# Ten of 32 weight casts moved to ScalarE, a rope turn read from PSUM, and a new order on every engine, in a latent-attention block with a gate

**Trace summary.** One profiled execution on the slowest core, in us unless ns is written; L12 is line 12 of the kernel. 1 busy time (PEld: TensorE's weight loads), 2 busy tenths in 40 slices (PEclk: granted clock), 3 DMA queues, 4 the chain that ended last, 5 costly groups with the idle time before them and its releaser, 6 DMA issues.

```text
span 145.2 us, 3459 instructions; the slowest of 8 cores (142.8 to 145.2 us)
## 1 busy us (share of the span) xinstructions
PE 135.5 (93%) x1220; PEld 118.6 (82%) x1220; DVE 121.2 (83%) x284; ACT 95.4 (66%) x253; POOL 89.2 (61%) x95
## 2 busy tenths in 40 slices
PE   7889789999899999999996999999999999999991
PEld 7779679999779899899884978788888987588891
DVE  0373689999997999999999799899979999895852
ACT  4135434559899899999975668659585787453520
POOL 4004756388849810599991076667759778699940
PEclk9999999999999999999999999999999999999999
DMA  5999999995999990000001985545264808070002
GB/s 147 173 314 313 326 299 324 360 305 187 288 309 320 300 326 27 0 5 0 2 7 59 305 223 212 181 185 181 108 163 203 257 34 271 29 284 0 0 5 72
DMA packets 6385, 25.78 MB, mean 178 GB/s; under 512 B 736, under 2 KB 1248, under 8 KB 4832
## 3 DMA queue, kind: packets, MB, share of 16 engines
q1 hardware_dynamic: 6368, 25.56, 55.5%
HBM read 25.30 MB, written 0.26 MB: 176 GB/s over the span
## 4 chain that ended last, share of the span: by engine, by line
PE 55%; DMA 16%; POOL 11%; DVE 8%; SPq 3%; issue 3%; ACT 2%; POOLq 0%; DVEq 0%; ACTq 0%
DMA wo_raw<-wo_t 9%; DMA sm_long<-wqa_t 7%; PE ps_t L570 5%; POOL x_t L1151 4%; POOL x_t L1148 3%; PE ps_y L452 3%; PE ps_y L454 3%; PE ps_y L453 3%; PE ps_long L605 2%; PE ps_gap L511 2%; PE ps_long L452 2%; PE ps_gap L519 2%; PE ps_long L454 2%; PE ps_long L453 2%; PE ps_short L452 2%
## 5 line engine op out<-in xcount | busy, mean ns | idle before, releaser
L1141 POOL TENSOR_TENSOR wo_lo<-wo_raw,wo_hi 128x512 fp32r<-128x512 f32 x11 | 14.5, 1323 | 10.5 <-DVE wo_hi L934 10.5
L908 DVE TENSOR_TENSOR pt_lo_long<-ps_t,pt_hi_long 128x512 f16<-128x512 f32 (+3 forms) x32 | 17.3, 580 | 0.8 <-ACT pt_hi_long L766 0.8
L766 ACT CAST pt_hi_long<-ps_t 128x512 f16<-128x512 f32 (+3 forms) x32 | 14.8, 510 | 3.4 <-PE ps_t L570 3.1
L755 ACT ACTIVATE p_long<-sm_long,row_min 128x1024 f32<-128x1024 f32 (+3 forms) x16 | 16.0, 1000 | 0.8 <-DVE row_min L893 0.8
L893 DVE CUSTOM_DVE_ANT_0 sm_long<-ps_long,causal 128x1024 f32<-128x1024 f32 (+3 forms) x16 | 16.2, 1014 | 0.2
L570 PE MATMUL ps_t<-ident,p_long 128*128 128x128 f32 x104 | 14.7, 276 | 0.7 <-DVE pt_lo_short L908 0.7
L775 ACT ACTIVATE o_row<-ps_pv,row_rcp 128x64 f32<-128x64 f32 x32 | 9.1, 318 | 6.7 <-PE ps_pv L593 3.8
L1119 POOL CAST b_hi<-pack 128x512 fp32r<-128x512 f32 x8 | 5.3, 668 | 12.9 <-DMA pack<-q_pack 11.1
L570 PEld LDWEIGHTS ps_t<-ident,p_long 128*128 128x128 f32 x104 | 11.7, 141 | 1.9 <-DVE pt_lo_short L908 1.2
L452 PE MATMUL ps_long<-k_hi,q_hi 128*128 128x512 f32 (+2 forms) x32 | 12.5, 390 | 0.0
L746 ACT COPY o_t<-ps_pv 64x128 f32<-64x128 f32 x32 | 8.3, 260 | 5.8 <-PE ps_pv L525 5.3
(11 more groups left out here) (277 smaller groups left out, 475.2 us busy)
## 6 DMA issues: line engine op xcount, KB each, us to landing
wo_raw<-wo_t SPq DMA_DIRECT2D x8, 1024.0 KB, 5.8
pack<-q_pack SPq DMA_DIRECT2D x8, 768.0 KB, 11.0
wv<-x SPq DMA_DIRECT2D x4, 256.0 KB, 6.2
wo_raw<-x SPq DMA_DIRECT2D x4, 256.0 KB, 12.6
x_t<-x_cols SPq DMA_DIRECT2D x4, 256.0 KB, 11.1
wo_raw<-w_scale SPq DMA_DIRECT2D x1, 1024.0 KB, 10.3
wo_raw<-w_zero SPq DMA_DIRECT2D x1, 1024.0 KB, 12.9
x_t<-w_int SPq DMA_DIRECT2D x1, 1024.0 KB, 14.0
```

Of the source, the lines that this page charges most:

```text
L755: act.activation(probs[:, 0:width], masked[:, 0:width], ACT.Exp, scale=-1.0, bias=row_min[:, u:u + 1], accum_out=row_sum[:, u:u + 1]).then ...
L766: act.copy(hi[:, c * BANK:c * BANK + width], ps_t[k % 2][:, 0:width]).then_inc(pt_hi, 1)
L908: dve.tensor_tensor(lo[:, cols], ps_t[k % 2][:, 0:width], hi[:, cols], ALU.subtract).then_inc(pt_done, 1)
L1141: pool.tensor_tensor(w_lo, w, f32(w_hi), ALU.subtract).then_inc(wo_done, 1)
```

**Starting point.**

- median of 3 runs: 149.65 us (146.44, 149.65, 161.22)
- the profiled execution: 146.98 us
- its span, slowest core: 145.2 us (cores 142.8 to 145.2)
- granted TensorE clock: 0.997 to 1.000 of full
- TensorE matmul busy: 135.5 us (93%)
- VectorE busy: 121.2 us (83%)
- ScalarE busy: 95.4 us (66%)
- GpSimd busy: 89.2 us (61%)
- load of the query weights (sm_long<-wqa_t): issued at 4.76 us, 10.26 us long in the chain of waits; the product with it starts at 15.16 us
- copy of a quad's queries (L712) on ScalarE: 0.59 us

**Computes.**

```python
x = L0_attn_x                                    # 1 x 1024 x 512
xn = _layernorm(x, axis=-1)
# attention over latents: 32 heads, 128 columns without and 64 with rope
q = _rms_norm(xn @ wq_a.T, q_norm_w) @ wq_b.T    # wq_a 192 x 512
q_pe = _apply_rope(q[..., 128:], cos, sin)
kv = xn @ wkv_a.T                                # 64 latents + 64 rope columns
k_pe = _apply_rope(kv[..., 64:], cos, sin)
kv_up = _rms_norm(kv[..., :64], kv_norm_w) @ wkv_b.T
scores = (q_nope . k_nope + q_pe . k_pe) * scale # causal
out = softmax(scores) @ v
s = out @ wo.T                                   # wo 512 x 4096
# gate: 4-bit weights, dequantised by group
g = _silu(xn @ (((W_q - zeros) * scales) * scale2 * mask).T + bias)
return x + s * g
```

**Patch.** ScalarE rounds the output weights of the ten even heads from 12 to 30, and VectorE keeps the other 22; GpSimd waits for the one or the other. For the five quads that VectorE turns, ScalarE copies only the 64 latent columns of each head out of PSUM, and VectorE reads the rope columns from PSUM itself, so that the bank is free only after that. The lists of all engines are in a new order: the tables and the query weights (`load_own_tables`, `load_query_weights`) are loaded ahead of the first pack and the key rope table, the own rows ahead of x(2), and the steps of the own rows come earlier. TensorE has 11 warm-up products for 8, five idle transposes after the first rows, and no longer the four after `queries(0)`.

```diff
+ACT_HEADS = range(12, NH, 2)
...
         elif kind == "w":
             eng.wait_ge(qw_done, j + 1)
+        elif kind == "q" and j in POOL_ROWS:
+            eng.wait_ge(qp_taken, j + 1)
         elif kind == "q":
-            eng.wait_ge(qp_taken, j + 1)
+            eng.wait_ge(turn_ready, 2 * rows_before(j) + 2)
...
+
+    def query_bank(j):
+        return bank_of("q", j)[:, :].rearrange("p (h c) -> p h c", h=QUAD)
...
-        load_key_weights(); load_x(0); load_x(1); load_x(2); load_x(3); load_own(); load_pack(0); load_key_rope(0)
-        load_query_weights(); load_own_tables(); load_pack(1); load_pack(2); load_x(4); load_x_t(4); load_x(5); load_pack(3)
-        load_own_mask(); load_x_t(5); load_x_t(6); load_x(6); load_x(7); load_x_t(7); load_pack(4); load_key_rope(1)
-        load_pack(5); load_pack(6); load_gate_tables(); load_gate_zeros(); load_gate_weights(); load_gate_mask(); load_pack(7)
-        load_wv(0); load_wo(0); load_gate_rows(); load_wv(1); load_wo(1); load_wo(2); load_wv(2); load_wo(3); load_wv(3)
-        load_wo(4); load_wo(5); load_wo(6); load_wo(7); store(0); store(1); stored()
+        load_key_weights(); load_x(0); load_x(1); load_own(); load_x(2); load_x(3); load_own_tables(); load_query_weights()
+        load_key_rope(0); load_pack(0); load_pack(1); load_pack(2); load_pack(3); load_x_t(4); load_x(4); load_own_mask()
+        load_x(5); load_x_t(5); load_x_t(6); load_x(6); load_x(7); load_x_t(7); load_pack(4); load_key_rope(1); load_pack(5)
+        load_gate_tables(); load_pack(6); load_gate_zeros(); load_gate_weights(); load_gate_mask(); load_pack(7); load_wv(0)
+        load_wo(0); load_wv(1); load_wo(1); load_wv(2); load_wo(2); load_wo(3); load_gate_rows(); load_wo(4); load_wo(5)
+        load_wv(3); load_wo(6); load_wo(7); store(0); store(1); stored()
...
-        warm_up(8); key_weight_means(); row_transposes(0); key_product(0); row_transposes(1); row_transposes(2)
-        row_transposes(3); key_product(1); key_product(2); key_product(3); own_transposes(); query_weights(0); own_products()
-        keep_warm(6, 1); query_latent_transposes(); query_weights(1); queries(0); keep_warm(4, 0); query_weights(2); queries(1)
-        key_product(4); query_transposes(0); queries(2); key_transposes(0); query_transposes(1); query_weights(3)
...
+        warm_up(11); key_weight_means(); row_transposes(0); keep_warm(5, 0); row_transposes(1); key_product(0)
+        row_transposes(2); own_transposes(); row_transposes(3); key_product(1); key_product(2); key_product(3); own_products()
+        query_weights(0); keep_warm(6, 1); query_latent_transposes(); query_weights(1); queries(0); query_weights(2)
+        queries(1); query_transposes(0); key_transposes(0); queries(2); query_transposes(1); key_product(4); query_weights(3)
+        scores(0); query_transposes(2); key_product(5); key_product(6); queries(3); scores(1); key_product(7)
+        prob_transposes(0); scores(2); prob_transposes(1); query_transposes(3); query_weights(4); scores(3)
...
                 act.wait_ge(qt_ready, j - 1)
-            act.copy(q_row[j % 2][:, :, :], bank_of("q", j)[:, :].rearrange("p (h c) -> p h c", h=QUAD)).then_inc(qp_taken, 1)
+            width = HW if j in POOL_ROWS else KL
+            act.copy(q_row[j % 2][:, :, 0:width], query_bank(j)[:, :, 0:width]).then_inc(qp_taken, 1)
...
+        def round_output_weights(head):
+            q = head // QUAD
+            act.wait_ge(wo_in[q % 2], 16 * (q // 2 + 1))
+
+            act.wait_ge(y_ready, head_before(head) + 1)
+            act.copy(wo_parts(head)[0], wo_raw[q % 2][:, head % QUAD, :]).then_inc(wo_hi_act, 1)
...
-        root_loaded(); rows_taken(0); rows_taken(1); rows_taken(2); own_deviations(); rows_taken(3); key_rope_columns(0)
-        own_taken(); key_squares(0); key_scales(0); query_norm_squares(); query_weights_taken(0); query_latents_taken()
...
+        root_loaded(); rows_taken(0); own_deviations(); rows_taken(1); rows_taken(2); own_taken(); rows_taken(3)
+        key_squares(0); query_norm_squares(); key_rope_columns(0); query_weights_taken(0); query_latents_taken(); key_scales(0)
...
+        softmax_exp(24); round_output_weights(12); prob_parts(23); attended_columns(10); round_output_weights(14)
+        softmax_exp(25); values_taken(3); prob_parts(24); attended_rows(22); attended_rows(23); softmax_exp(26); prob_parts(25)
+        attended_columns(11); round_output_weights(16); softmax_exp(27); attended_rows(24); values_taken(4); attended_rows(25)
+        prob_parts(26); round_output_weights(18); softmax_exp(28); softmax_exp(29); prob_parts(27); attended_columns(12)
...
         def query_rows(j):
 
-            rope = q_row[j % 2][:, :, KL:HW]
+            rope = query_bank(j)[:, :, KL:HW]
             if rows_before(j) > 0:
                 dve.wait_ge(second_rows, rows_before(j))
             dve.wait_ge(qp_taken, j + 1)
             dve.wait_ge(rows_in, 16)
             dve.tensor_tensor(turn_a[:, :, :], rope, by_quad(cos_q), ALU.mult).then_inc(turn_ready, 1)
             dve.tensor_tensor(pairs(turn_b[:, :, :]), swapped(rope), pairs(by_quad(sin_q)), ALU.mult).then_inc(turn_ready, 1)
+            if j >= 2:
+                dve.wait_ge(qt_ready, j - 1)
             dve.wait_ge(turn_ready, 2 * rows_before(j) + 2)
-            dve.tensor_tensor(rope, turn_a[:, :, :], turn_b[:, :, :], ALU.add).then_inc(second_rows, 1)
+            dve.tensor_tensor(q_row[j % 2][:, :, KL:HW], turn_a[:, :, :], turn_b[:, :, :], ALU.add).then_inc(second_rows, 1)
 
         def key_statistics(i):
             dve.wait_ge(x_in[i], 16)
...
-        shares_set(); key_weights_centred(); key_statistics(0); key_statistics(1); key_statistics(2); key_statistics(3)
-        own_statistics(); key_variances(0); own_rows_normalised(); key_sums(0); key_norms(0); key_reciprocals(0)
-        key_latents(0); query_latents(); query_weight_rests(0); query_latent_rests(); key_weights(0); key_rope_scaled(0)
...
+        shares_set(); key_statistics(0); key_weights_centred(); own_statistics(); own_rows_normalised(); key_statistics(1)
+        key_statistics(2); key_statistics(3); key_variances(0); key_sums(0); query_latents(); key_norms(0)
+        query_weight_rests(0); key_reciprocals(0); query_latent_rests(); key_latents(0); key_weights(0); query_weight_rests(1)
...
+        round_output_weights(11); value_rests(2); row_reciprocal(23); prob_rests(22); masked_scores(26)
+        round_output_weights(13); prob_rests(23); masked_scores(27); prob_rests(24); masked_scores(28)
+        round_output_weights(15); row_reciprocal(24); value_rests(3); prob_rests(25); masked_scores(29)
+        round_output_weights(17); row_reciprocal(25); value_rests(4); row_reciprocal(26); round_output_weights(19)
+        prob_rests(26); prob_rests(27); row_reciprocal(27); round_output_weights(21); masked_scores(30); prob_rests(28)
+        value_rests(5); round_output_weights(23); row_reciprocal(28); masked_scores(31); prob_rests(29); row_reciprocal(29)
...
             w = wo_raw[q % 2][:, head % QUAD, :]
-            pool.wait_ge(wo_hi_ready, head + 1)
+            if head in ACT_HEADS:
+                pool.wait_ge(wo_hi_act, sum(h in ACT_HEADS for h in range(head + 1)))
+            else:
+                pool.wait_ge(wo_hi_ready, sum(h not in ACT_HEADS for h in range(head + 1)))
             pool.tensor_tensor(w_lo, w, f32(w_hi), ALU.subtract).then_inc(wo_done, 1)
 
...
-        output_weights(23); output_weights(24); output_weights(25); output_weights(26); bias_added(); output_weights(27)
+        output_weights(23); bias_added(); output_weights(24); output_weights(25); output_weights(26); output_weights(27)
...
```

More of the change, by code:

```diff
@@ L672, in _ @@
[L672 to L695, removed]
@@ new lines, in _ @@
+        weighted_latents(0); prob_transposes(2); scores(4); queries(4); scores(5); query_weights(5); weighted_latents(1)
+        prob_transposes(3); scores(6); key_transposes(1); prob_transposes(4); attended_transposes(0); scores(7)
+        query_transposes(4); weighted_latents(2); weighted_latents(3); prob_transposes(5); scores(8); attended_transposes(1)
+        queries(5); prob_transposes(6); weighted_latents(4); weighted_latents(5); scores(9); query_weights(6)
+        query_transposes(5); prob_transposes(7); scores(10); attended_transposes(2); prob_transposes(8); weighted_latents(6)
@@ new lines, in _ @@
+        weighted_latents(7); scores(11); prob_transposes(9); queries(6); scores(12); attended_transposes(3)
+        prob_transposes(10); weighted_latents(8); query_transposes(6); weighted_latents(9); scores(13); prob_transposes(11)
+        attended_transposes(4); query_weights(7); scores(14); weighted_latents(10); prob_transposes(12); weighted_latents(11)
+        scores(15); scores(16); attended_transposes(5); prob_transposes(13); queries(7); scores(17); weighted_latents(12)
+        weighted_latents(13); prob_transposes(14); query_transposes(7); scores(18); attended_transposes(6); scores(19)
```

(46 more changed lines are left out.)

81 lines of the change are left out of this document (19 added, 62 removed).

**Outcome.** Change in run time: -0.77%.

The changed kernel takes 146.16 us (median; 145.54 to 159.3, 19 runs) where the kernel before takes 147.28 us (19 runs). The ratio is 0.9923, with a 95% interval of 0.9899 to 0.9948: 0.8% faster, about 1.1 us. Ratios leave out runs in a slower state, such as those at 158.8 and 159.3 us, in which two or four cores show a granted clock of 0.83 to 0.90; 161.22 us, one of the three times behind the 149.65 us of the first table, lies as high. The forecast was 1.4% under the profiled execution before, 2.1 us; the direction held, and the size was about half.

The account below looks back on a forecast made before the run. TensorE was taken as the bound; 146.98 - 0.3 (casts) - 0.7 (turned rows, 55 to 80 us) - 0.8 (earlier query weights) - 0.3 (idle transposes) = about 144.9 us, 1.4% less, with a range of 142.4 to 148.2 us.

Parts of the forecast that it names:

- TensorE is the bound, so only its waits can be won: Whole kernel: TensorE busy 135.5 of 145.2 us, so work shed by other engines wins nothing by itself.
- The ten casts moved to ScalarE bring back 0.3 us: Output weight casts: about 6.7 us moves from VectorE to ScalarE, of which some 0.3 us comes back.
- The turn from PSUM spares ScalarE about 1 us and VectorE nothing: Five ScalarE copies of 0.59 us shorten by perhaps 0.2 us each, off the path; a bank is held longer.
- From 55 to 80 us, 0.7 us, half of the wait for turned rows: TensorE idles 1.45 us there, nearly all one wait for VectorE's turned rows; having these earlier wins 0.7 us.
- The start, 0.8 us because the query weights load earlier, and 0.3 us for idle transposes that go: From 13 to 30 us: query weights with 2.5 us less ahead win 0.8 us, dropped idle transposes 0.3 us.
- The strongest way to the other side, a late pack that stalls the query weights by 2 us: Start: late first pack costs 2 us, held banks 1.5 us, giving 150.5 us; slower by over 2% had chance 0.11.

Follow-up runs that it names:

- the turn and the one swap: Kernel before, with the rope turn from PSUM and the first value rests ahead of VectorE's cast of head 0; ratio to the kernel before 1.0014.
- the casts back and the old end of the list: Changed kernel, all 32 casts on VectorE, its list from the cast of head 24 on in the old order; ratio to the kernel before 1.0051.
- the one swap undone: Changed kernel, with VectorE's cast of head 0 put back ahead of the first value rests; ratio to the kernel before 1.0033.

**Why the forecast had the right sign and twice the size.**

**The measured outcome and its main cause.** The change makes the kernel 0.8% faster (ratio 0.9923, 0.9899 to 0.9948). TensorE bounds it, at 136.7 busy of 143.7 us, and what the change wins is one wait of TensorE: 1.5 us at 76 us, for the last rows of queries whose rope columns VectorE turns. It stands in the trace of the kernel before on all eight cores; in that of the changed one no core waits there, and some wait 0.2 to 0.4 us for an earlier quad's turned rows near 36 us. How far TensorE has got with its own work (each matmul counted at one duration for its shape, median of the cores) shows the same: the changed kernel is level with the one before at 55 us, 0.75 us behind at 75 us, 0.76 us ahead at 80 us, and 0.53 us ahead at 138 us. The wait went because the two products of a turn take 0.41 us each from PSUM, where the last ones took 1.33 and 1.49 us from SBUF while GpSimd was dequantising. These 0.53 us are those of one execution of each kernel, and all runs together gain 1.1 us, so up to half of the gain isn't placed.

**But the turn pays only in lists made for it.** With the turn alone in the old lists the ratio was 0.9989 (0.9958 to 1.0019): TensorE was 1.24 us ahead at 80 us and 0.22 us at 110 us. With the turn and the ten casts moved and the old lists kept it was 1.0043. The other way round, the new lists without the turn took 1.0085, and without the casts on ScalarE 1.0113, or 1.0051 with the end of VectorE's list put in a better order. None of the parts has the gain by itself; it is that of the set. One link was traced: VectorE's list waits for the load of the first output weights, which is issued at 76.2 us before and after (medians of the cores), since GpSimd's dequantising ahead of it has not changed. A VectorE that is earlier only stands there longer, and what counts is which steps stand behind the cast that needs this load. With the first value rests put behind it again, the changed kernel lost all its gain (1.0033, 0.9997 to 1.0068); TensorE's own work was 0.76 us later at 138 us, half of that loss, and the other half is open (the granted clock was 0.98 to 0.99 in that run). With one step more taken from behind it, four of eight cores waited 0.7 to 1.6 us for the next one, and the ratio was 0.996 (0.9925 to 0.9994), no better than the change. And in the old lists with the turn, taking the value rests from behind that cast removed the wait for them but won no time (1.0014, 0.9987 to 1.0041).

The steps of the prediction, one by one:

- *TensorE is the bound, so only its waits can be won.* This held. VectorE shed 12.4 us of 121.2 us, and the time fell by 1.1 us.
- *The ten casts moved to ScalarE bring back 0.3 us.* Nothing of it is seen: from 80 to 130 us, where they lie, TensorE's lead went from 0.76 to 0.35 us. What they do is to keep VectorE out of the way in the new lists; with them back, and in the better order, TensorE lost 0.9 us more behind 80 us, in a run whose clock had also fallen between 13 and 50 us.
- *The turn from PSUM spares ScalarE about 1 us and VectorE nothing.* The first half held (copies of 0.59 us became 0.37 us, five times). The second was wrong: the turn was taken to cost the same from either place. In the kernel before its first product took 421 ns at the least and 1330 ns at the most for one shape, and such a spread says that something stretches it. VectorE's turns went from 10.2 to 6.6 us.
- *From 55 to 80 us, 0.7 us, half of the wait for turned rows.* The size was right, from -0.07 to +0.76 us, 0.83 us, but by luck in its make-up. The wait went whole, 1.5 us, and 0.7 us was lost ahead of it, from 55 to 75 us, 0.4 us of it in a new wait for rows that GpSimd turns. It went by the shorter turn, not just by the order as the prediction argued, and about a third of the lead was given back behind.
- *The start, 0.8 us because the query weights load earlier, and 0.3 us for idle transposes that go.* **This is the step that failed**, and it is half of the forecast: at 55 us the lead was -0.07 us. The load itself did as forecast: it had 2.5 us less ahead of it, and it landed at 11.7 for 14.5 us, 2.8 us earlier (medians of the cores, unless said otherwise). The wait of 1.1 to 1.3 us for the query latents went too. But the path from there to the first queries was wrong. The product with the query weights started only 1.0 us earlier (13.78 for 14.74 us), as TensorE was still at its key products. The first queries also need the first pack of head weights, which came 2.9 us later (its first cast at 15.11 for 12.20 us); the prediction counted 0.6 MB more ahead of it, and the new list has 0.8 MB, since the key rope table went ahead too. And they need two steps of VectorE, the rests of that pack's weights and of the latents. VectorE now does its key scales between the latents and the first of these, and started it at 17.9 for 17.8 us, though its latents were 1.0 us earlier. So the first queries started at 19.78 for 19.50 us. And the idle work did not go but grew: 33 matmul records (22 warm-up, 11 idle transposes) for 26. The six more of warm-up stand ahead of all real work, which starts at 5.91 us for 4.63 us on the slowest core of each trace, and TensorE's own work is 0.88 us behind at 13 us. That none of the 1.1 us came is shown; how it divides between these causes is not, as no run took one of them back alone.
- *The strongest way to the other side, a late pack that stalls the query weights by 2 us.* The pack came 2.9 us later, and TensorE's wait for a pack was 0.2 to 0.6 us on three cores and none on the others. The new list puts the product with the query weights ahead of it.

The Trainium skill (SBUF — State Buffer, Who interferes with whom) says that a VectorE instruction with two SBUF inputs contends with a GpSimd instruction that reads SBUF, and that one with at most one SBUF input, outside the two-port modes, does not. The trace agrees: with `q_row` and the table both in SBUF the first product of a turn took 421 to 1330 ns, with one input in PSUM 413 to 425 ns. In the kernel before, the products that had no data instruction of GpSimd beside them (two or three on each core) took 0.41 to 0.43 us from SBUF; the last two, with its dequantising beside them, took 1.33 to 1.37 and 1.49 us on all eight cores. By the same section a VectorE cast can contend with GpSimd too, where it runs in a two-port mode; whether it does here isn't shown, but VectorE's casts of one shape took 0.40 to 1.52 us before and 0.40 to 1.54 us after, and ScalarE's 0.62 to 0.65 us.

What stays open is which steps of the new lists keep the lead behind 85 us. In the old lists with the turn and the one swap it fell from 0.73 us at 85 us to -0.22 us at 110 us, and in the changed kernel it did not; no single step was isolated. Nor was the order of the loads priced by itself: with the old loads in the new lists (1.0288) TensorE stood 0.8 to 2.6 us for the own rows, which its new list has earlier, and the first queries started at 21.95 us. The runs come from two chips, and the changed kernel was not measured again beside the later ones.

**What to carry to other kernels.**

Where one engine is nearly full, follow its own work over time against the kernel before, and not the busy time of the others: what a helper engine sheds comes back only where that engine waited for it, and only if the next thing waited for is earlier too. When loads are reordered, follow every load and every step that the first consumer needs; here one load landed 2.8 us earlier, another 2.9 us later, and the consumer started 0.3 us later. In an in-order list, whatever stands behind a step that waits for a load waits for that load. Moving the next steps of the full engine ahead of it, or back behind it, took away or brought back the wait for them in all three runs that tried it, but the time followed in only one, so the next wait has to be looked for first. Lists that fit their durations this tightly have to be changed together with them, since each part taken back here cost 1 to 4%.

**What the runs showed of the hardware.**

A VectorE product of 128x256 with both inputs in SBUF took 0.41 to 0.43 us with no data instruction of GpSimd beside it and 1.33 to 1.37 us beside its dequantising (with one input's pairs swapped, 1.49 us), and 0.41 to 0.43 us with one input in PSUM, beside that dequantising too. Casts of 128x512 took 0.40 to 1.54 us on VectorE and 0.62 to 0.65 us on ScalarE; the ten that moved are slower there than VectorE's best, and never as slow as its worst. The granted clock differed between kernels whose lists differ by a few steps: with the casts back and the old end of the list the profile shows a mean of 0.86 of full speed on core 4 from 30 to 50 us, with TensorE busy throughout, and with the one swap undone 0.86 on core 4 too; in the changed kernel it was 1.00, with TensorE busy for 19.2 of 20 us (core 7). Both runs at 0.86 are from one chip, on which two kernels with mostly the old lists kept 1.00, and the changed kernel's chip isn't recorded, so chip and lists aren't told apart. The cause was not looked for.
